# k and h of later blocks scaled and offset in the layout by channels, with the scales and offsets read back from memory as rows

## The edit

In the layout by channels, mean and deviation belong to columns. For the later blocks the kernel now keeps the scales (rs) and the offsets (minus mean times rs) of a block's 512 tokens in one small array `norm`, turns it with one transpose into 8 rows, stores those to memory, and reads them back spread over all partitions. h of blocks 1 to 3 is then x1 times scale plus offset, in two VectorE operations for each half of the channels (`make_h`), in place of the normalisation on ScalarE, 8 transposes and 2 copies for each block. k of blocks 2 and 3 is made in the same way from x (`make_k`), in place of its normalisation and 8 transposes; k of block 1 stays as it was. The logits of later blocks come from x1 itself: the gate weights are centred once at the start (two small matmuls and two VectorE operations), and the logits less their maximum are multiplied by rs. The denominators go into the buffer of k, so that they no longer wait until the first exponentials have been multiplied by v, and the slots of many steps move.

```diff
 BESIDE = {
-    "load_k": (1, 0), "load_v": (3, 0), "k_statistics": (10, 1), "k_offsets": (11, 2), "k_normalise_0": (11, 2),
-    "k_normalise_1": (11, 2), "k_normalise_2": (12, 2), "k_normalise_3": (12, 2), "exps": (13, 4), "own_exps": (15, 4), "turn_k": (14, 4),
-    "new_sums_0": (15, 5), "new_sums_1": (15, 5), "load_x": (15, 6), "weigh_new_0": (16, 6), "weigh_new_1": (17, 6),
-    "denominator_0": (17, 7), "denominator_1": (18, 7), "weigh_0": (18, 7), "weigh_1": (19, 7), "first_steps": (18, 7),
-    "weighed_sums_0": (19, 8), "weighed_sums_1": (20, 8), "numerator": (21, 10), "quotient_0": (22, 11),
-    "x1_0": (23, 12), "x1_1": (24, 13), "turn_x1": (25, 14), "h_statistics": (26, 15), "h_normalise": (27, 16),
-    "turn_h": (28, 17), "logits": (29, 18), "route": (30, 19), "turn_cw": (31, 20),
+    "load_k": (1, None), "load_v": (3, 0), "k_statistics": (10, 0), "k_offsets": (11, 1), "k_normalise_0": (11, None),
+    "k_normalise_1": (11, None), "k_normalise_2": (12, None), "k_normalise_3": (12, None), "k_rows_out": (None, 2),
+    "k_rows_in": (None, 3), "k_make": (None, 5), "exps": (13, None), "own_exps": (15, None), "late_exps": (None, 6),
+    "turn_k": (14, None), "new_sums_0": (15, 7), "new_sums_1": (15, 7), "load_x": (15, 2), "weigh_new_0": (18, 7), "weigh_new_1": (19, 7),
+    "denominator_0": (16, 8), "denominator_1": (17, 8), "weigh_0": (16, 8), "weigh_1": (17, 8), "first_steps": (20, 8),
+    "weighed_sums_0": (18, 9), "weighed_sums_1": (19, 9), "numerator": (21, 10), "quotient_0": (22, 11),
+    "x1_0": (22, 12), "x1_1": (23, 13), "turn_x1": (24, 14), "h_statistics": (24, 14), "h_offsets": (25, 15),
+    "logits": (25, 15), "h_rows_out": (26, 16), "route": (26, 16), "h_rows_in": (27, 17), "turn_cw": (28, 18),
+    "h_make_0": (29, 19), "h_make_1": (30, 20),
 }
 
-INVERT = ({18: (0,), 19: (1,), 20: (2, 3), 21: (4, 5), 22: (6, 7)},
-          {8: (0,), 9: (1, 2), 10: (3,), 11: (4, 5), 12: (6, 7)})
+INVERT = ({17: (0,), 18: (1,), 19: (2,), 20: (3, 4), 21: (5,), 22: (6, 7)},
+          {9: (0,), 10: (1, 2), 11: (3, 4), 12: (5, 6), 13: (7,)})
...
 def program(nc, x_tok, x_chan, v_chan, w_all, consts, out):
     cw_rows = nc.dram_tensor("cw_rows", (BLOCKS, EXPERTS, TOK), F32, kind="Internal").ap()
+    k_rows = nc.dram_tensor("k_rows", (BLOCKS, 2 * TOK), F32, kind="Internal").ap()
+    h_rows = nc.dram_tensor("h_rows", (BLOCKS, 2 * TOK), F32, kind="Internal").ap()
...
-        minus_mrs = sb("minus_mrs", [P, RUNS])
+        norm = sb("norm", [P, 2, RUNS])
+        rs, minus_mrs = norm[:, 0, :], norm[:, 1, :]
         lmax = sb("lmax", [P, RUNS])
         lsub = sb("lsub", [P, RUNS, EXPERTS])
...
+
+        norm_rows = e2_cw[0:2 * RUNS, TOK:TOK + STEPS]
+
+        h_scale, h_offset = chan(v_a)[:, 0, :], chan(v_a)[:, 1, :]
+
+        xk = tokm(xk_den)
+
+        k_scale, k_offset = chan(xk_den)[:, 0, :], chan(xk_den)[:, 1, :]
 
         den0 = x_x1[1]
...
             def logits(u):
+
+                b = UNITS[u][0]
                 if u < 2:
+                    pe.wait_ge(gate_centred.sem, 1)
                     pe.wait_ge(h_lo_ready.sem, h_lo_ready.at(u))
+                else:
+                    pe.wait_ge(h_bn.sem, h_bn.at(u))
+                rows = chan(b_h) if u < 2 else chan(x_of(b))
                 for i in range(runs_of(u)):
                     n = seq0(u) + i
-                    pe.wait_ge(h_ready.sem, h_ready.at(u, bank_mates(u, i)))
+                    if u < 2:
+                        pe.wait_ge(h_ready.sem, h_ready.at(u, bank_mates(u, i)))
                     for c in range(CC):
                         mm = nc.tensor.matmul(ps_mix[:, 0, i * EXPERTS:(i + 1) * EXPERTS],
-                                              chan(b_h)[:, c, n * P:(n + 1) * P], gw[:, c, :],
+                                              rows[:, c, n * P:(n + 1) * P], gw[:, c, :],
                                               start=(c == 0), stop=(c == CC - 1))
                 mm.then_inc(logits_ready.sem, 1)
 
+            def turn_norm():
+
+                return nc.tensor.transpose(ps_mix[0:2 * RUNS, 0, 0:P], norm[:, :, :].rearrange("p k n -> p (k n)"), ident[:, :])
+
             def turn_cw(u):
                 pe.wait_ge(cw_ready.sem, cw_ready.at(u))
+                if u >= 2:
+                    pe.wait_ge(h_norm_kept.sem, h_norm_kept.at(u))
                 for i in range(runs_of(u)):
                     mm = nc.tensor.transpose(ps_mix[0:EXPERTS, 0, i * P:(i + 1) * P], cw[:, seq0(u) + i, :],
...
                     turn_k(due("turn_k", n))
                 if due("turn_x1", n):
                     turn_x1(due("turn_x1", n))
-                if due("turn_h", n):
-                    turn_h(due("turn_h", n))
                 if due("logits", n):
                     logits(due("logits", n))
+                if due("k_rows_out", n):
+                    u = due("k_rows_out", n)
+                    pe.wait_ge(k_mrs.sem, k_mrs.at(u))
+                    pe.wait_ge(cw_copied.sem, cw_copied.at(u - 1))
+                    turn_norm().then_inc(k_norm_turned.sem, 1)
+                if due("h_rows_out", n):
+                    u = due("h_rows_out", n)
+                    pe.wait_ge(h_mrs.sem, h_mrs.at(u))
+                    pe.wait_ge(lsub_ready.sem, lsub_ready.at(u))
+                    turn_norm().then_inc(h_norm_turned.sem, 1)
                 if due("turn_cw", n):
                     turn_cw(due("turn_cw", n))
 
+            pe.wait_ge(half_ready.sem, 1)
+            pe.wait_ge(consts_in.sem, 16)
+            for c in range(CC):
+                mm = nc.tensor.matmul(ps_gate[:, 0, 0:EXPERTS], minus_half[:, 0:1].to_broadcast([P, P]), gw[:, c, :],
+                                      start=(c == 0), stop=(c == CC - 1))
+            mm.then_inc(gate_sums.sem, 1)
             pe.wait_ge(ident_ready.sem, 1)
             turn_k(0)
...
                     last = nc.scalar.copy(one_seq(num_y, u, i)[:, :, 0], one_seq(v_a, u, i)[:, :, 0])
                 last.then_inc(y0_ready.sem, 1)
 
-            def whole_h(u):
-                for i0 in range(0, RUNS, 2):
-                    i1 = bank_mates(u, i0)
-                    act.wait_ge(h_turned.sem, h_turned.at(u, i1))
-                    nc.scalar.copy(runs(b_h)[:, :, i0:i1, :],
-                                   ps_tok[:, i0:i1, :].rearrange("p n (c t) -> p c n t", c=CC)
-                                   ).then_inc(h_ready.sem, i1 - i0)
+            def store_k_rows(u):
+                act.wait_ge(k_norm_turned.sem, k_norm_turned.at(u))
+                nc.scalar.copy(norm_rows, ps_mix[0:2 * RUNS, 0, 0:P]).then_inc(k_norm_kept.sem, 1)
+                act.wait_ge(k_norm_kept.sem, k_norm_kept.at(u))
+                act.dma_start(k_rows[UNITS[u][0]].rearrange("(r t) -> r t", t=STEPS), norm_rows
+                              ).then_inc(k_rows_stored.sem, 16)
+
+            def read_k_rows(u):
+                b = UNITS[u][0]
+                act.wait_ge(k_bn.sem, k_bn.at(u))
+                act.wait_ge(k_rows_stored.sem, k_rows_stored.at(u))
+                act.dma_start(xk_den[:, :], k_rows[b:b + 1, :].broadcast_to([P, 2 * TOK])).then_inc(k_rows_read.sem, 16)
+
+            def late_exps(u):
+
+                act.wait_ge(cw_stored.sem, cw_stored.at(u - 1))
+                for c in range(CC):
+                    act.wait_ge(k_made.sem, k_made.at(u, c + 1))
+                    nc.scalar.activation(chan(e2_cw)[:, c, :], chan(e1_h)[:, c, :], ACT.Exp,
+                                         bias=u_min[:, c:c + 1]).then_inc(e2_ready.sem, 1)
+                for c in range(CC):
+                    nc.scalar.activation(chan(e1_h)[:, c, :], chan(e1_h)[:, c, :], ACT.Exp,
+                                         bias=minus_u[:, c:c + 1]).then_inc(e1_ready.sem, 1)
+
+            def store_h_rows(u):
+                act.wait_ge(h_norm_turned.sem, h_norm_turned.at(u))
+                nc.scalar.copy(norm_rows, ps_mix[0:2 * RUNS, 0, 0:P]).then_inc(h_norm_kept.sem, 1)
+                act.wait_ge(h_norm_kept.sem, h_norm_kept.at(u))
+                act.dma_start(h_rows[UNITS[u][0]].rearrange("(r t) -> r t", t=STEPS), norm_rows
+                              ).then_inc(h_rows_stored.sem, 16)
+
+            def read_h_rows(u):
+                b = UNITS[u][0]
+                act.wait_ge(ev_ready.sem, ev_ready.at(u))
+                act.wait_ge(ev2_ready.sem, ev2_ready.at(u))
+                act.wait_ge(y0_ready.sem, y0_ready.at(u))
+                act.wait_ge(h_rows_stored.sem, h_rows_stored.at(u))
+                act.dma_start(v_a[:, :], h_rows[b:b + 1, :].broadcast_to([P, 2 * TOK])).then_inc(h_rows_read.sem, 16)
 
...
                         act.wait_ge(ev_ready.sem, ev_ready.at(u - 1))
                         act.wait_ge(y0_ready.sem, y0_ready.at(u - 1))
                     else:
-                        act.wait_ge(x1_new.sem, x1_new.at(u - 1))
+                        act.wait_ge(h_made.sem, h_made.at(u - 1))
```

(134 more changed lines are left out.)

## The computation

```python
k = layernorm(x)                               # over the channels, no weights
y = wkv(time_decay, time_first, k, ctx)        # a recurrence over the 128 tokens:
    # e1 = exp(pp - q), e2 = exp(u + k_t - q)
    # y_t = (e1 * aa + e2 * v_t) / (e1 * bb + e2); aa, bb decay and take in exp(k_t) * v_t, exp(k_t)
x1 = x + tanh(g_xattn) * y
h = layernorm(x1)
scores = softmax(h @ gate_w.T)                 # 16 experts; the best 6 of each token keep their score
cw = scores of the best 6, else 0
ffn = sum over e of cw[:, e] * (silu(h @ w_gate[e].T) * (h @ w_up[e].T)) @ w_down[e].T
out = x1 + tanh(g_ffn) * ffn
```

## The kernel as it stood

| | |
|---|---|
| median of 3 runs | 423.34 us (423.23 to 423.55) |
| the profiled execution | 423.15 us, span 421.4 us |
| granted TensorE clock | 1.00 over the whole span |
| TensorE (PE) busy | 397.8 us, 94% |
| VectorE (DVE) busy | 247.3 us, 59% |
| ScalarE (ACT) busy | 183.2 us, 43% |
| GpSimd (POOL) busy | 200.3 us, 48% |
| DMA | 39.86 MB, mean 95 GB/s |

### Its profile

One profiled execution on the slowest core, in us unless ns is written; L12 is line 12 of the kernel. 1 busy time (PEld: TensorE's weight loads), 2 busy tenths in 40 slices (PEclk: granted clock), 3 DMA queues, 4 the chain that ended last, 5 costly groups with the idle time before them and its releaser, 6 DMA issues.

```text
span 421.4 us, 5843 instructions
## 1 busy us (share of the span) xinstructions
PE 397.8 (94%) x1990; PEld 334.2 (79%) x1990; DVE 247.3 (59%) x487; ACT 183.2 (43%) x326; POOL 200.3 (48%) x170
## 2 busy tenths in 40 slices
PE   1699999898999999999999999999999999999996
PEld 0579988786788888887888888888888888888884
DVE  5888555599635445998536535997536423233332
ACT  5563757635446237233445247233445232322321
POOL 4895666877952232942423333844323332323322
PEclk9999999999999999999999999999999999999999
DMA  7546243335210532321211532322112322212111
GB/s 235 178 121 197 88 128 87 114 121 172 95 68 13 162 125 66 121 73 53 76 51 59 166 103 70 106 75 71 55 51 60 114 72 60 75 51 75 59 66 51
DMA packets 22446, 39.86 MB, mean 95 GB/s; under 512 B 3392, under 2 KB 6496, under 8 KB 22416
## 3 DMA queue, kind: packets, MB, share of 16 engines
q1 hardware_dynamic: 17104, 28.47, 21.3%
q10 hardware_dynamic: 5312, 11.01, 8.3%
HBM read 37.24 MB, written 2.23 MB: 94 GB/s over the span
## 4 chain that ended last, share of the span: by engine, by line
PE 52%; DVE 1%; DVEq 0%; issue 0%
PE ps_y L382 6%; PE ps_y L379 6%; PE ps_y L378 6%; PE ps_gate L378 6%; PE ps_gate L379 6%; PE ps_up L378 5%; PE ps_gate L382 5%; PE ps_up L379 5%; PE ps_up L382 5%; PE ps_mix L438 1%; DVE x_x L1024 0%; PE ps_mix L427 0%; PE ps_mix L417 0%; PE ps_mix L399 0%; PE ps_mix L446 0%; DVE x_x L1076 0%
## 5 line engine op out<-in xcount | busy, mean ns | idle before, releaser
L837 POOL TENSOR_TENSOR a_lo<-a,a_hi 128x512 fp32r<-128x512 f32 (+1 forms) x98 | 123.7, 1263 | 204.3 <-ACT a_hi L723 204.1
L1090 DVE TENSOR_TENSOR ps_up<-a,ps_up 128x512 f32<-128x512 f32 (+1 forms) x92 | 59.9, 651 | 132.9 <-PE ps_up L382 99.8
L723 ACT CAST a_hi<-a 128x512 fp32r<-128x512 f32 (+1 forms) x98 | 56.6, 577 | 181.7 <-DVE a L1093 175.2
L378 PE MATMUL ps_gate<-h_hi,w_hi 128*128 128x512 f32 (+1 forms) x196 | 73.3, 379 | 0.8 <-ACT a L710 0.3
L378 PE MATMUL ps_y<-a_hi,w_hi 128*128 128x512 f32 (+1 forms) x196 | 71.4, 369 | 0.8 <-ACT a_hi L723 0.8
L378 PE MATMUL ps_up<-h_hi,w_hi 128*128 128x512 f32 (+1 forms) x196 | 71.5, 369 | 0.0
L379 PE MATMUL ps_gate<-h_hi,w_lo 128*128 128x512 f32 (+1 forms) x196 | 71.2, 368 | 0.0
L379 PE MATMUL ps_up<-h_hi,w_lo 128*128 128x512 f32 (+1 forms) x196 | 71.2, 368 | 0.0
L379 PE MATMUL ps_y<-a_hi,w_lo 128*128 128x512 f32 (+1 forms) x196 | 71.1, 367 | 0.0
L710 ACT ACTIVATE a<-ps_gate 128x512 f32<-128x512 f32 (+1 forms) x98 | 54.0, 552 | 32.3 <-PE ps_gate L382 30.5
L1093 DVE TENSOR_TENSOR a<-ps_up,cw_b 128x512 f32<-128x512 f32 (+1 forms) x92 | 59.8, 650 | 8.1 <-DMA cw_b<-cw_rows 5.1
(11 more groups left out here) (108 smaller groups left out, 392.0 us busy)
## 6 DMA issues: line engine op xcount, KB each, us to landing
cw_b<-cw_rows SPq DMA_DIRECT2D x29, 256.0 KB, 3.2
w_raw<-w_all ACTq DMA_DIRECT2D x12, 384.0 KB, 3.9
w_raw<-w_all SPq DMA_DIRECT2D x10, 384.0 KB, 3.6
cw_b<-cw_rows SPq DMA_DIRECT2D x14, 224.0 KB, 2.9
cw_b<-cw_rows SPq DMA_DIRECT2D x14, 192.0 KB, 3.0
cw_b<-cw_rows SPq DMA_DIRECT2D x14, 160.0 KB, 2.5
cw_b<-cw_rows SPq DMA_DIRECT2D x17, 128.0 KB, 2.8
out<-x_x SPq DMA_DIRECT2D x8, 256.0 KB, 4.5
```

The lines of the kernel that those rows point to most:

```text
L378: nc.tensor.matmul(dst, w[0], m_hi, start=start, stop=False)
L723: nc.scalar.copy(a_hi[:, n % 2, 0:w], a32[:, n % 2, 0:w]).then_inc(a_hi_ready.sem, 1)
L837: nc.gpsimd.tensor_tensor(a_lo[:, n % 2, 0:w], a32[:, n % 2, 0:w], a_hi[:, n % 2, 0:w].bitcast(F32), ALU.subtract).then_inc(a_lo_ready.sem, 1)
L1090: nc.vector.tensor_tensor(up, a, up, ALU.mult).then_inc(gu_ready.sem, 1)
```

## On the chip

New time over old: 1.0136, so slower.

The changed kernel takes 430.03 us (median of 4 runs, 427.72 to 430.93) against 423.28 us before (median of 4 runs, 422.27 to 423.55); the ratio is 1.0136, 95% interval 1.0093 to 1.0179, so it is slower by 1.4%. The profiled execution took 429.23 us with a span of 427.5 us, 6.1 us more than before. TensorE's busy time is the same (398.1 us); VectorE has 262.8 against 247.3 us, ScalarE 173.1 against 183.2.

What follows compares the result with a forecast made beforehand. TensorE was taken to bound the kernel, never standing in the later blocks. The sum was 423.3 - 4.4 + 1.0 - 1.3 + 1.0 = 419.6 us; the forecast was faster, at 419.7 us, between 417.8 and 422.0 us.

Steps and rivals of the forecast that it cites:

- what TensorE's stream loses: TensorE: five groups of eight transposes go, 4.4 us less; five single transposes of scales and offsets come, 1.0 us more.
- the first block: TensorE's wait of 2.46 us before the last four transposes of x1 falls to 1.2 us, 1.3 us won.
- VectorE's wait of 3.19 us for GpSimd's product: First block, before the denominator: this wait, which had held up x1, was to go.
- up to 1 us of new waits over both blocks: Later blocks: sums, reciprocals and quotients pressed into slots 7 to 13 make TensorE wait, counted as 1.0 us more.
- about a microsecond later: Later blocks: VectorE reaches the last x1 that much later, with its work in slots 7 to 13 against 5 to 13.
- the late exponentials have slots of slack and should not show: Later blocks: late exponentials, like row reads and the four products and sums for h, add no time.
- The rival that was named: Later blocks: VectorE overruns and ScalarE holds tiles up; 4 to 5 us of stalls, 424.3 us; no chance given.
- its first half: VectorE's denser slots 9 to 13, with two long scans in slot 9, overrun by 2 us or more per later block.
- Its second half: ScalarE, waiting in its own order for stored results and row reads before the late exponentials, holds tiles up.

## Looking back

### Why the prediction was wrong

It forecast 419.7 us, faster, and the kernel took 430.03 us. A slot here is the time of TensorE for one tile, 4.08 us, and x1 is what TensorE transposes at the end of slot 14 while it prepares the next block.

**The main cause.** VectorE has x1 of the next block ready 3.7 and 3.3 us after TensorE needs it, where TensorE stood 0.5 and 0.0 us before, and twice TensorE's clock falls to half behind such a stand for about 3.4 us, at 1.6 us each time. Of the 6.1 us between the two profiled executions the new waits are +5.95 us, the half clock +3.25 us, the start and the one stand for an activation +0.85 us, and the transposes taken out -3.97 us. With the transposes of x1 and all behind them one slot (4.08 us) later, and everything that the change added still in place, the kernel took 421.61 us, less than the kernel before beside it (424.10 us). With k of the last two blocks made by tokens again in the old slots it took 421.75 us. The other executions of the kernel before had half clock as well, so the share of 3.25 us holds for these two executions; what filling the stands gave back, 3.7 us in the medians, is the measure that doesn't rest on them.

**Right: what TensorE's stream loses.** The prediction took five groups of eight transposes at 0.87 us for 4.4 us less, and five single ones at 0.2 us for 1.0 us more, -3.4 us in sum. The traces show -3.97 us over the blocks. Where k's transposes left a slot, it fell from 4.88 to 4.08 us and the next one from 4.20 to 4.08 us, 0.92 us in all; where a single transpose of the scales came, the slots around it rose from 4.08 to 4.11 and 4.19 us, 0.14 us in all. So the group was a little under-estimated and the single one over-estimated. Not in the sum were 0.4 us in the first two slots, where the kernel now also centres the gate weights, and 0.4 us at a stand in slot 19 of the first block.

**Right in direction, too small a gain: the first block.** A wait of 1.2 us was forecast in place of 2.46 us; it was 1.93 us, so 0.5 us was won and not 1.3 us. The prediction let VectorE's wait of 3.19 us for GpSimd's product go; in its place VectorE waited 2.54 us for ScalarE's exponential. The sum of that block came out at +0.04 us, since 1.62 us of half clock stood behind the wait.

**Wrong: "up to 1 us of new waits over both blocks".** This is the step that failed; it was 6.5 us. The prediction put VectorE "about a microsecond later" at the last x1 without a sum beside it. In the second block it was 3.28 us later (200.93 against 197.65 us, with TensorE's slots at the same times), and there was no slack to take that up: the prediction read from the rows of 225 to 325 us that TensorE never stands in the later blocks, but in the second block it already stood 0.52 us for x1. In the third block, measured from TensorE's slots, x1 was 5.3 us later, and 2.0 us of slack were there.

Two parts make the 3.28 us. First, VectorE begins its unbroken run of work up to x1 2.16 us later (172.88 against 170.72 us). The exponentials of the late k stand in slot 6 on ScalarE, between two loads of its function table, and before in slot 4; the activation of tile 8 comes behind them at 172.24 us, VectorE waits 0.70 us for it, and the denominators now come behind tile 8 and not ahead of it. So the prediction's "the late exponentials have slots of slack and should not show" failed too. Second, the same operations take 28.05 instead of 26.93 us; the two scans are 0.84 us of it (4.39 against 3.55 us). The long scans alone don't bring a stand: with k by tokens in the old slots they took 4.39 us as well, and TensorE waited for nothing there.

With k made by tokens but put into the late slots the waits were 1.9 us each and the time 426.06 us; VectorE's run began at 173.15 us and took only 26.75 us, so the late start alone makes over half of the waits. The rest, read from the traces and not tested one by one, is the longer run and TensorE's own earliness: without the transposes of k it comes to the waiting ones 0.74 us sooner. That GpSimd's work beside the scans stretches them is not tested either. Taking the copy of the first steps out of ScalarE's way in slot 8 changed nothing (429.42 us, the same 8.9 us of waits): it held up tile 9, which has the denominators before it anyway.

**Wrong: no term for the clock.** The prediction counted a wait at its length. Here a wait of 1.9 to 3.7 us was followed, in two of three cases, by about 3.4 us at the lower of the clock's two levels (1.2 against 2.4 GHz), 1.6 us lost each time. Filled with matmuls whose result nobody reads, the same waits had no such stretch, and the kernel took 426.34 us, 3.7 us less by medians. The Trainium skill, "TensorE: Matmul & The Clock Gate", section "Part 1: The HAM clock gate (the "warmup" mystery)", says that the low rate is the default, that activity lifts it, and that the number of slow matmuls at a kernel's start differs from run to run. The first fits these traces, where the slow stretches of the prepared blocks lie behind a stand. The second the page says of the start only; here it holds in mid-kernel too: by their mean clocks, executions of one kernel had none, one, two or more such stretches, 1.6 us apart in time.

**The rival that was named came true in its first half.** The prediction's other side was a VectorE whose denser slots 9 to 13 run over by 2 us or more in each later block, for 4 to 5 us of stalls and 424.3 us. It was named, but the forecast gave it no weight. The new stalls were 6.5 us and the half clock came on top. Its second half, tiles held up by ScalarE's waits for results and rows, did not show on TensorE, which has no wait of that kind in the later blocks; ScalarE held VectorE up, by the place of its exponentials.

### What to carry to other kernels

Before steps of a second engine are moved later, find the unbroken run of work that ends at the instruction the first engine waits for. Add it up from the time at which it will really start, with the durations that its operations have in the trace, and compare the end with the time at which the first engine needs it; here the start alone moved by 2.2 us, against a slack of none and of 2.0 us. Work taken off the first engine makes that need earlier: 0.74 us of transposes taken off came back as 0.74 us of wait. If the sum is over, move the waiting instruction a slot later: here that alone turned 430.0 into 421.6 us.

### What the runs showed of the hardware

- A stand of TensorE of 1.9 to 3.7 us can bring half clock for about 3.4 us behind it, 1.6 us lost, but need not: the kernel before stood 2.46 us without it in its profiled execution, and the stand of 3.32 us in the third block of the changed kernel had none, while one of 1.93 us in the first block did. The stand of 1.9 us in the first block, with the same slots, had none in the profiled executions of two other kernels.
- In these traces operations on two tensors that VectorE and GpSimd run at once vary in length by nearly a factor of two: a scan of 128x512 has 1.20 us as its shortest and 2.24 us as its longest, and GpSimd's difference 1.29 us as its median and 2.27 us as its longest. The two scans took 2.34 us in slot 7, where GpSimd's difference began 1.2 us before their end and was itself 2.26 us long, and 4.39 us in slot 9, where GpSimd's two products and a difference of 2.20 us ran beside them. The Trainium skill, "GPSIMD Engine Reference", section "1. Specifications", names contention with VectorE instructions that have two inputs in SBUF; the scans have two, and the trace fits it, though no run took GpSimd's work away from beside them.
